# Join of tails and output node stage as one pipeline of tile pairs, with skip and residual in one product

### Which function is being tuned?

```python
q, k, v = x@Wq + bq, x@Wk + bk, x@Wv + bv          # per head
e = edge_attr * We
alpha = sum(q[dst] * (k[src] + e)) / sqrt(d)
ex = exp(alpha - segment_max(alpha, dst)[dst])
w = ex / max(segment_sum(ex, dst)[dst], 1e-16)
agg = segment_sum(w * (v[src] + e), dst)
skip = x@Wskip + bskip
out = concat_heads(agg + skip) @ Wo + bo + x
out = (out - mean) * rsqrt(var + 1e-5) * gamma + beta
# and outside of the layer, on all rows
x = layernorm(x + out)
```

### Which lines change?

In `middle`, the skip's weights become Wskip times Wo plus the identity, so that one product gives the skip after Wo and the residual x together; `h_now` holds that. The sums of We by head times Wo, with the combined bias as a first row, go into `tri`. GpSimd adds beta to `x_now` once a pair has been transposed. `tail_nodes` replaces `join_tails` and `finish`: after the start that finds the maxima over edge tiles, one block takes 13 pairs of tiles through join, division, transposes, product, both normalizations and the store of each pair. GpSimd does gain and beta, ScalarE both normalizations' application. Nine one-hots are made ahead and two more in each step. The loads of the tile names come first.

In this diff, lines of only "..." leave lines out, and eight leading spaces are cut.

```diff
+        ps_turn, ps_both, ps_edge = bank[6][:, 0:P], bank[7][:, 0:D], bank[2][0:H + 1, 0:D]
+        skipT, spans = tensor("skipT", [P, P]), tensor("spans", [P, H + 1])
...
+                sp.wait_ge(c["beta"], NG)
...
+                    if n % 2 == 0:
+                        c.ready(pool, "tr", n // 2)
+                        here = x_now[:, n:min(n + 2, NT), :]
+                        pool.tensor_tensor(here, here, bc[:, B_B3:B_B3 + 1, :].broadcast_to([P, min(2, NT - n), D]), ALU.add).then_inc(c["beta"], 1)
...
+                nc.tensor.transpose(ps_turn, wm[:, W_Q + 3, :], ident[:, :]).then_inc(turned, 1)
                 pe.wait_ge(folded, 1)
                 nc.tensor.matmul(ps_row, b_skip[:, 0:1], wm[:, W_O, :], start=True, stop=True).then_inc(columns, 1)
+                pe.wait_ge(turned, 2)
+                nc.tensor.matmul(ps_both, skipT[:, :], wm[:, W_O, :], start=True, stop=True).then_inc(turned, 1)
+                pe.wait_ge(blended, 4)
+                pe.wait_ge(folded, 2)
+                nc.tensor.matmul(ps_edge, spans[:, :], wm[:, W_O, :], start=True, stop=False)
+                nc.tensor.matmul(ps_edge, ident[0:1, 0:H + 1], wr[0:1, R_O, :], start=False, stop=True).then_inc(blended, 1)
+                pe.wait_ge(blended, 6)
 
...
-                            pe.wait_ge(folded, 2)
+                            pe.wait_ge(turned, 4)
...
+                dve.wait_ge(turned, 1)
+                dve.tensor_copy(skipT[:, :], ps_turn).then_inc(turned, 1)
...
+                dve.tensor_tensor(q_all[:, 2, 0:D], ident[:, :], bc[:, B_WE, :], ALU.mult).then_inc(blended, 1)
+                dve.memset(spans[:, 0:1], 0.0).then_inc(blended, 1)
+                dve.wait_ge(turned, 3)
+                dve.tensor_tensor(wm[:, W_Q + 3, :], ps_both, ident[:, :], ALU.add).then_inc(turned, 1)
+                dve.wait_ge(blended, 2)
+                dve.tensor_reduce(spans[:, 1:H + 1], q_all[:, 2, 0:D].rearrange("p (h d) -> p h d", d=HD), AX.X, ALU.add).then_inc(blended, 2)
+                dve.wait_ge(blended, 5)
+                dve.tensor_copy(tri[0:H + 1, :], ps_edge).then_inc(blended, 1)
...
-def join_tails(att):
...
+def tail_nodes():
...
+        z, rows = tmp("z", [TP, NT, TK, P]), tmp("g", [P, NT, RW])
+        num, den, inv = ([tmp(f"{k}{s}", [P, 2, w]) for s in range(2)] for k, w in (("num", MW), ("den", H), ("inv", H)))
+        agg, edge = ([tmp(f"{k}{s}", [P, 2, w]) for s in range(2)] for k, w in (("agg", D), ("edge", H + 1)))
+        aT, eT = tmp("aT0", [P, 2 * P]), tmp("eT0", [H + 1, 2 * P])
+        aT, eT = [aT, tmp("aT1", [P, 2 * P])], [eT, tmp("eT1", [H + 1, 2 * P])]
+        stat, mv, std = ([tmp(f"{k}{s}", [P] + w) for s in range(2)] for k, w in (("stat", [NT, 6]), ("mv", [NT, 2]), ("std", [3, NT])))
+        bank = [st.enter_context(nc.psum_tensor(f"n4_ps{k}", [P, BANK], F32)) for k in range(8)]
+        ps_n, ps_t, ps_o, ps = bank[0:3], bank[3:5], bank[5:7], bank[6:8]
...
+                sp.dma_start(ht[:, :, :], headtail).then_inc(named, 16)
+                sp.dma_start(lastrow[:, :], lasthead).then_inc(named, 16)
                 sp.dma_start(tail[:, :, :], tails(sums_att, RW)).then_inc(loaded, 16)
...
+                for g in range(NG):
+                    c.ready(sp, "norm2", g)
+                    at, end = tiles(g)[0] * P, tiles(g)[-1] * P + P
+                    if end <= N:
+                        sp.dma_start(out[at:end, :].rearrange("(j p) f -> p j f", p=P), pair(h_now, g)).then_inc(stored, 16)
+                    else:
+                        sp.dma_start(out[at:N, :], h_now[0:N - at, tiles(g)[0], :]).then_inc(stored, 16)
+                sp.wait_ge(stored, NG * 16)
...
+                def fetch(g):
+                    for n in tiles(g):
+                        pool.indirect_dma_start(rows[:, n, :], None, sums_att[:, :],
+                                                bass.IndirectOffsetOnAxis(ap=end_row[:, n:n + 1], axis=0)).then_inc(ends_in[g], 16)
+                def gain(g):
+                    c.ready(pool, "norm", g)
+                    pool.tensor_tensor(pair(h_now, g), pair(h_now, g), bc[:, B_G3:B_G3 + 1, :].broadcast_to([P, len(tiles(g)), D]), ALU.mult).then_inc(c["gain"], 1)
+                    c.ready(pool, "gain", g)
+                    pool.tensor_tensor(pair(h_now, g), pair(h_now, g), pair(x_now, g), ALU.add).then_inc(c["sum"], 1)
+                in_steps(0, NG, [(5, gain), (0, fetch)])
...
+                def join(g):
+                    c.free(pe, "num", g, 3)
+                    for i, n in enumerate(tiles(g)):
+                        c.ready(pe, "z", n)
+                        for k in range(TK):
+                            last = nc.tensor.matmul(ps_n[g % 3][:, i * RW:(i + 1) * RW], z[:, n, k, :], scaled[:, k, :], start=(k == 0), stop=(k == TK - 1))
                     last.then_inc(c["zt"], 1)
+                def turn(g):
+                    c.ready(pe, "agg", g)
+                    c.free(pe, "at", g, 2)
+                    for i in range(len(tiles(g))):
+                        nc.tensor.transpose(ps_t[g % 2][:, i * P:(i + 1) * P], agg[g % 2][:, i, :], ident[:, :])
+                        last = nc.tensor.transpose(ps_t[g % 2][0:H + 1, (2 + i) * P:(3 + i) * P], edge[g % 2][:, i, :], ident[:, :])
+                    last.then_inc(c["tr"], 1)
+                def product(g):
+                    c.ready(pe, "at", g)
+                    c.free(pe, "res", g, 2)
+                    for i in range(len(tiles(g))):
+                        here = ps_o[g % 2][:, i * D:(i + 1) * D]
+                        nc.tensor.matmul(here, eT[g % 2][:, i * P:(i + 1) * P], tri[0:H + 1, :], start=True, stop=False)
+                        last = nc.tensor.matmul(here, aT[g % 2][:, i * P:(i + 1) * P], wm[:, W_O, :], start=False, stop=True)
+                    last.then_inc(c["mm"], 1)
+                in_steps(0, NG, [(2, turn), (0, join), (2, product)])
...
+                def root(k):
+                    name = "2"[:k]
+                    def do(g):
+                        c.ready(act, f"var{name}", g)
+                        nc.scalar.activation(span(std[k], g, 0), mv[k][:, tiles(g)[0]:tiles(g)[-1] + 1, 1], ACT.Sqrt, bias=eps5[:, :]).then_inc(c[f"std{name}"], 1)
+                    return do
+                def norm(k):
+                    name = "2"[:k]
+                    def do(g):
+                        c.ready(act, f"shift{name}", g)
+                        for n in tiles(g):
+                            last = nc.scalar.activation(h_now[:, n, :], h_now[:, n, :], ACT.Identity, bias=std[k][:, 2, n:n + 1], scale=std[k][:, 1, n:n + 1])
+                        last.then_inc(c[f"norm{name}"], 1)
+                    return do
+                def move(g):
+                    c.ready(act, "tr", g)
+                    c.free(act, "mm", g, 2)
+                    nc.scalar.activation(aT[g % 2][:, 0:width(g)], ps_t[g % 2][:, 0:width(g)], ACT.Copy)
+                    nc.scalar.activation(eT[g % 2][:, 0:width(g)], ps_t[g % 2][0:H + 1, 2 * P:2 * P + width(g)], ACT.Copy).then_inc(c["at"], 1)
+                in_steps(0, NG, [(4, norm(1)), (2, root(0)), (2, norm(0)), (0, move), (3, root(1))])
...
+                def hot(n):
+                    if n < NT:
+                        dve.tensor_tensor(z[:, n, :, :], iota[0:TP, :].unsqueeze(1).broadcast_to([TP, TK, P]),
+                                          key_rel[:, n, :].unsqueeze(2).broadcast_to([TP, TK, P]), ALU.is_equal).then_inc(c["z"], 1)
+                for k in range(2):
+                    last = dve.memset(edge[k][:, :, 0:1], 1.0)
+                last.then_inc(one_in, 1)
+                for n in range(3):
+                    hot(n)
+                dve.wait_ge(named, 32)
...
+                hot(3)
+                hot(4)
...
+                hot(5)
...
+                hot(6)
...
+                dve.tensor_tensor(scaled[:, :, 0:D].rearrange("p k (h d) -> p k h d", d=HD),
+                                  tail[:, :, 0:D].rearrange("p k (h d) -> p k h d", d=HD),
+                                  sc[:, 0, :, :].unsqueeze(3).broadcast_to([TP, TK, H, HD]), ALU.mult)
+                dve.tensor_tensor(scaled[:, :, D:MW].rearrange("p k (a h) -> p k a h", h=H),
+                                  tail[:, :, D:MW].rearrange("p k (a h) -> p k a h", h=H),
+                                  sc[:, 0, :, :].unsqueeze(2).broadcast_to([TP, TK, 2, H]), ALU.mult)
...
+                for n in range(7, ZA):
+                    hot(n)
+                def raw(g):
+                    c.ready(dve, "zt", g)
+                    dve.wait_ge(ends_in[g], 16 * len(tiles(g)))
+                    c.free(dve, "agg", g, 2)
+                    for i, n in enumerate(tiles(g)):
+                        w, to = joined(g)[:, i, MW:RW], num[g % 2][:, i, :]
+                        dve.scalar_tensor_tensor(to[:, 0:D].rearrange("p (h d) -> p h d", d=HD), w.unsqueeze(2).broadcast_to([P, H, HD]), 1.0,
```

(130 more changed lines are left out.)

103 lines of the change are left out of this document (removed).

### What does the profiler show before the change?

One profiled execution on the slowest core, in us unless ns is written; L12 is line 12 of the kernel. 1 busy time (PEld: TensorE's weight loads), 2 busy tenths in 40 slices (PEclk: granted clock), 3 DMA queues, 4 the chain that ended last, 5 costly groups with the idle time before them and its releaser, 6 DMA issues. The chain is left out here.

```text
span 1844.3 us, 31565 instructions
## 1 busy us (share of the span) xinstructions
PE 1303.4 (71%) x7909; PEld 1093.7 (59%) x7909; DVE 1128.9 (61%) x2902; ACT 940.3 (51%) x1973; POOL 1018.1 (55%) x955
## 2 busy tenths in 40 slices
PE   3576776999997698987999953556566566652681
PEld 2344334888786687976898932555455555552650
DVE  4899995787776443977561153555555555556625
ACT  0277776889883264632664363644444444530022
POOL 4777775777760013453543325777777777773211
PEclk9889888999999799988999977787887877786755
DMA  5244444889750254553344314888988888962001
GB/s 165 80 153 139 140 153 161 291 298 305 259 147 14 90 197 174 189 191 116 127 178 165 146 58 126 241 246 233 251 237 240 241 243 233 262 199 73 14 0 35
DMA packets 214315, 314.16 MB, mean 170 GB/s; under 512 B 31478, under 2 KB 159989, under 8 KB 214064
## 3 DMA queue, kind: packets, MB, share of 16 engines
q1 hardware_dynamic: 110970, 153.96, 26.0%
q0 software_dynamic: 33488, 81.02, 15.3%
q10 hardware_dynamic: 69734, 77.65, 13.1%
HBM read 223.87 MB, written 88.67 MB: 169 GB/s over the span
## 5 line engine op out<-in xcount | busy, mean ns | idle before, releaser
L439 POOL DMA_INDIRECT fr_ring<-table,src_i x392 | 388.9, 992 | 135.7 <-issue 117.0
L1812 POOL DMA_INDIRECT e_kv<-kv_table,e_idx x392 | 392.8, 1002 | 119.5 <-issue 119.5
L1826 PE MATMUL e_q<-e_qs,e_mask 128*128 128x136 f32 x784 | 165.1, 389 | 220.5 <-DVE e_wq L1932 192.2
L1826 PEld LDWEIGHTS e_q<-e_qs,e_mask 128*128 128x128 f32 x784 | 151.3, 284 | 226.9 <-issue 164.8
L1048 POOL CAST ly_af<-ly_au 128x3200 fp32r<-128x3200 uint16 x47 | 134.3, 2867 | 165.7 <-DVE ly_part L1417 73.9
L735 PE MATMUL fe_ps<-fe_space 128*128 128x400 bf16 x591 | 152.8, 406 | 75.5 <-DVE fe_space L827 60.7
L735 PEld LDWEIGHTS fe_ps<-fe_space 128*128 128x128 bf16 x591 | 86.5, 146 | 141.7 <-issue 112.1
L1109 PE MATMUL ly_ps<-ly_af,ly_x_high 128*128 128x256 f32 (+1 forms) x650 | 163.7, 292 | 8.7 <-ACT ly_af L1228 8.0
L1864 ACT ACTIVATE e_mask<-e_drow,e_neg_dst 128x128 f32<-128x128 uint16 x392 | 120.6, 388 | 89.9 <-DMA e_dh<-in_dsthead 68.4
L827 DVE TENSOR_SCALAR fe_space<-fe_space,fr_key 128x400 bf16<-128x400 f16 x591 | 163.7, 341 | 3.2 <-PE fe_ps L735 2.6
L1109 PE MATMUL ly_ps<-ly_af,ly_x_low 128*128 128x256 f32 (+1 forms) x650 | 159.9, 287 | 0.0
(11 more groups left out here) (384 smaller groups left out, 2982.2 us busy)
## 6 DMA issues: line engine op xcount, KB each, us to landing
ly_au<-edge_counts SPq DMA_DIRECT2D x88, 800.0 KB, 4.5
sums_att<-e_row ACTq DMA_DIRECT2D x56, 532.0 KB, 4.2
q_starts<-fe_space SPq DMA_DIRECT2D x56, 476.0 KB
e_qs<-q_starts SPq DMA_DIRECT2D x56, 476.0 KB
fe_edge<-in_edgesT ACTq DMA_DIRECT2D x98, 256.0 KB
edge_counts<-fe_space ACTq DMA_DIRECT2D x25, 800.0 KB, 3.6
e_drow<-dst_short SPq DMA_DIRECT2D x56, 224.0 KB
fr_ring<-table,src_i POOLq DMA_INDIRECT x392
```

The lines of the kernel that those rows point to most:

```text
L439: pool.indirect_dma_start(f.ring[:, n % RB, t, 0:D], None, tab[0][:, :], bass.IndirectOffsetOnAxis(ap=src_i[:, at:at + 1].bitcast(U32), ax ...
L1812: pool.indirect_dma_start(kv[s][:, t, :], None, kv_table[:, :], bass.IndirectOffsetOnAxis(ap=idx[s][:, t:t + 1].bitcast(U32), axis=0)).the ...
L1826: last = nc.tensor.matmul(in_bank(ps_q, t, QW), mask[s][:, t, :], qs[s][:, t, :], start=True, stop=True)
```

### How long did it take before?

| | us |
|---|---|
| measured, median of three runs | 1842.27 |
| lowest and highest run | 1841.56, 1845.05 |
| the profiled execution's own time | 1846.06 |
| its span | 1844.3 |

### Did it help?

The kernel now needs 3.0% less time.

The changed kernel takes 1785.25 us (median of eight runs, 1783.82 to 1793.47), the kernel before 1841.61 us in the same runs. The ratio is 0.9696, with a 95% interval of 0.9679 to 0.9714. The profiled execution took 1783.77 us with a span of 1781.7 us. The prediction was 1794 us, 1778 to 1816 us.

The account below looks back on a forecast made before the run. VectorE was to bound the tail's pair steps: 77 us of steps, 4 fill, 11 drain, 8 store make 100 against 139.6; with 10 from the earlier start and 2 paid in the node stage, about 48 saved: 1794 us, range 1778 to 1816.

Parts of the forecast that it names:

- The main cause: Tail: phases from the joins to the second norm, 130.6 us in a row, become thirteen overlapped pair steps.
- The slower case: Tail: the chain VectorE, TensorE, ScalarE, GpSimd doesn't overlap between pairs; steps of 13 us, end at 1860 us; slower: chance 0.03.
- The start: Ahead of the joins: only nine of 25 one-hots stay there, so the first join starts some 10 us sooner.
- The steps: Thirteen pair steps of the tail: VectorE bounds them, 4.5 to 5 us each, plus 1.26 us for one-hots in the first eight.
- Collisions: Tail steps: GpSimd's gain and sum of each pair collide with VectorE, adding about 0.7 us per step.
- The node stage: Stage before the edges: pays some 2 us for blending the weights, in front of its pipeline.
- TensorE's clock: Tail steps: if TensorE stays at the granted clock of 0.50, it bounds a step at 8 to 9 us; range's upper part.
- the likely case: Tail steps bound by VectorE rather than by TensorE at clock 0.50; whole kernel 1794 us.

### Why was the prediction right in the total, and where its terms were off?

- **The main cause.** The forecast was that phases in a row would become overlapped steps. That is the main cause of the 56.4 us: the tail fell from 162.80 to 96.53 us, and 44.7 of these 66.3 us are time in which VectorE did nothing (70.8 us before, 26.1 us after). When the same kernel took one pair after the other, with the same counts of instructions, its tail was 214.45 us and the whole 1909.46 us, slower than the 1839.38 us before the change in the same session, though VectorE worked less there than before the change (78.87 against 92.03 us). Up to 40 us of that tail may come from a join that stood in the way of each pair's products; by this estimate it would still be some 175 us without. So the 21.6 us that VectorE works less in the changed tail (92.03 to 70.42 us) make nothing shorter without overlap; what they would be worth in phases in a row, and what each merged or removed operation is worth inside the pipeline, was not tried.
- **The slower case.** If pairs didn't overlap, steps of 13 us and an end at 1860 us were forecast. Without overlap a pair took 14 to 16 us and the kernel 1909.46 us, so this price was too low. By the prediction's own terms 13 steps of 13 us and 8 us to store give 1872 us.
- **The start.** Some 10 us sooner to the first join were predicted; it was 23.2 to 10.75 us, 12.5 us. Seven one-hots and not nine stand ahead of the join: the other two start at 1695.90 us, as the join does, and 18 of 0.63 us are 11.3 us. Building all 25 one-hots before the first division left the first join where it was, but put off that division, and the kernel took 1802.87 us (the kernel before 1839.38 us in that session), 17.6 us more than the changed kernel's 1785.25.
- **The steps: the sum was too high, and the limit was misnamed.** 100 us from the first join to the end were predicted; it was 85.8: 4.5 until VectorE's first operation on a joined pair (predicted 4), 66 for thirteen steps (77), 9.4 until the last store is issued (11), 6.0 after it (8). The prediction said that VectorE's work bounds a step, at 4.5 to 5 us, plus 1.26 for one-hots, plus 0.7 for collisions; its 77 us are the sum at 4.5 us, and at 5 us it would be 84. This work is the term that was over-sized: VectorE was busy 60.26 us from the first join to the end, 11.6 of them on one-hots, which leaves 3.7 us for a pair. The first three steps were short too, 3.3 to 4.7 us, with the pipeline still filling. Once it was full, the steps were 5.3 to 5.8 us with one-hots and 5.75 us without. With one-hots VectorE worked 28.38 of the 32.22 us of six steps, near the limit that was named; but the steps without them got no shorter, so that what they saved in work came back as waiting. In one of the last, without one-hots, VectorE worked about 4 us of 5.76 and stood still for 1.66 us, until a root that ScalarE had on its list behind longer work; TensorE, busy 4.46 us, didn't set that step. With this root put first on ScalarE's list the kernel took 1776.98 us (the kernel before again 1839.38 us), VectorE's wait for it fell from 13.8 to 0.4 us, and the steps without one-hots from 5.75 to 4.0 us. So the work was over-sized, and an unforeseen wait gave a part of that back.
- **Collisions.** The prediction put in 0.7 us per step, 9 us, for GpSimd and VectorE getting in each other's way. They do: a VectorE operation on two elements for each partition, the last of each normalization ahead of its application, took 0.67 us instead of 0.16 and ended with GpSimd's addition (VectorE from 1755.87 to 1756.54 us, GpSimd from 1755.81 to 1756.53 us). All 26 of this operation took 7.1 us in place of some 4.2 us at 0.16, so in it the collisions cost 3 us. The Trainium skill, in "SBUF — State Buffer" under "SBUF: two separate sides", calls the port pair of these two engines an exclusive lock: against a GpSimd operation that reads SBUF, a VectorE operation with two inputs there, as this one has, fully blocks if it starts second. The order and the two endings here agree with it.
- **The node stage: under-sized.** 2 us were predicted for blending the weights ahead of the pipeline. The stage grew by 8.3 us, from 67.45 to 75.77. The blending itself came out as forecast: from the stage's start to the first relu it went from 4.48 to 6.32 us, 1.8 us more. The rest, which the prediction left out, is GpSimd's addition of beta to each pair of tiles: in seven of the thirteen pairs it holds up a VectorE operation on two elements, 0.17 to 0.70 us, some 3.8 us in all, and its 0.73 us stand between the scatters that GpSimd also issues, so that the last scatter starts later (1132.86 us, 3.0 us after the start of the last copy on ScalarE; before, 0.8 us after it), 2.2 us in all. With the additions taken out, the operation is back at 0.169 us and the stage at 69.79 us, the 6.0 us that these two make up.
- **TensorE's clock.** The upper end of the range stood for steps of 8 to 9 us at a granted clock of 0.50, the lower of the two levels (1.2 GHz). In the changed kernel the clock was 0.83 over the joins and the likely case held. The mechanism is real, though: with all one-hots ahead, after 5.97 us of an idle TensorE, three steps took 7.8 to 8.3 us at a mean clock of 0.60, with TensorE never idle; and without the additions of beta two steps took 7.8 us at 0.50. Why the clock stayed low so much longer there than in the changed kernel is open.

The two errors, 16 us too little saved in the tail and 6 us too little charged to the node stage, partly cancel; the total was 9 us too high. That it came so close is partly luck: with the node stage as forecast, the time would have been some 1779 us, at the edge of the range of 1778 to 1816 us.

### What carries over to other kernels?

When phases are turned into a pipeline, write down for each engine in what order its list stands, and look for a short operation that another engine waits for but that is queued behind longer work: here such a root cost some 8 us beside a tail of 97. Work that fills such a wait is nearly free where it stands (steps with two one-hots took 5.3 to 5.8 us, steps without 5.75 us), and moving it ahead costs time: 16 one-hots of 0.63 us, 10 us, cost 17.6 us here. A small addition given to an idle engine is not free if that engine shares something with a busy one, or issues transfers that the stage's end waits for: 13 additions of 0.73 us cost a stage 6 us.

### What did the runs show of the hardware that was not expected?

An operation of VectorE on two numbers for each partition can take as long as one of GpSimd on 256: 0.67 to 0.74 us in place of 0.16, in both stages. In the node stage six of the seven long operations end before GpSimd's recorded addition does (one from 1104.20 to 1104.90 us beside an addition recorded from 1104.80 to 1105.53 us), so the record of GpSimd doesn't bound the hold-up there; taking the additions away removed it all the same. The scatter that GpSimd issues just ahead of the addition isn't what holds VectorE up: in the kernel before, and without the additions, the same operation starts, in six of the pairs, some 0.4 us after a scatter too, and takes 0.17 us. And a pipeline that needs TensorE for about 4.2 us of a 5.3 us step at the higher clock level needs it for 7.8 us at the lower, and becomes bound by it: without the additions of beta, the products of successive pairs started 4.17 us apart at a granted clock of 1.00 (1701.78 to 1714.29 us) and 7.80 us apart at 0.50 (1726.92 to 1734.72 us), with TensorE busy without a gap both times.
